# Stores of G's first group move from SyncE's DMA queue to ScalarE's

### What does this kernel compute?

```python
def attn(x):                       # x: (16, 4096, 1024), weights 1024 x 1024
    q = x @ Wq.T + bq; k = x @ Wk.T + bk; v = x @ Wv.T + bv
    s = q @ k.T / 32
    w = softmax(where(causal, abs(s), -inf))
    return (w @ v) @ Wo.T + bo

def ffn(x):
    return x @ quantize_int4(kernel) + bias + (x @ a) @ b     # rank 16

x = x + layernorm(attn(layernorm(x)))
x = x + layernorm(ffn(layernorm(x)))
```

### Which lines change?

SyncE no longer issues the four stores of G's first group between Wv's loads. ScalarE issues them behind its copies, as it already does for all later groups. Wv's loads from the third on keep waiting for the copies that the stores ahead of them waited for; what comes behind the last Wv load on SyncE (`boT`, four loads of x) no longer waits for the last two copies.

```diff
@@ a_steps
     for k in range(8):
         out.append(("WL", k, 0))
-        if k % 2:
-            out.append(("GS", k // 2))
     out.append(("BO",))
@@ scalar_a, kind "G"
-                if a and c % 2:
+                if c % 2:
                     s.wait_ge(g_ev, n + 1)
                     g_store(s, a, pr)
@@ merge_load
             if j == 0:
                 sp.wait_ge(castq_d, 16)
+                if k >= 2:
+                    sp.wait_ge(g_ev, k // 2 * 2)
             sp.wait_ge(castk_d, 16)
@@ sync_a
-            elif kind == "GS":
-                sp.wait_ge(g_ev, 2 * a + 2)
-                g_store(sp, 0, a)
```

### What did one profiled run look like?

One profiled execution on the slowest core, in us unless ns is written; L12 is line 12 of the kernel. 1 busy time (PEld: TensorE's weight loads), 2 busy tenths in 40 slices (PEclk: granted clock), 3 DMA queues, 4 the chain that ended last, 5 costly groups with the idle time before them and its releaser, 6 DMA issues.

```text
span 1708.6 us, 27689 instructions; the slowest of 8 cores (1705.9 to 1708.6 us)
## 1 busy us (share of the span) xinstructions
PE 1688.3 (99%) x8555; PEld 786.4 (46%) x8555; DVE 991.9 (58%) x1840; ACT 655.7 (38%) x855; POOL 314.4 (18%) x950
## 2 busy tenths in 40 slices
PE   7999999999999999999999999999999999999998
PEld 3544444444444444444444444444444444444443
DVE  4777775555413455555565666676666665554555
ACT  3543333333213343433343434444443343433351
POOL 0431111111000111121212222222222212111112
PEclk9999999999999999999999999999999999999999
DMA  9888889795231344554455465677654445434332
GB/s 298 275 233 224 222 222 253 199 263 148 63 104 38 68 99 128 126 143 116 127 139 121 125 172 146 178 210 210 178 124 120 124 123 125 116 90 113 98 89 84
DMA packets 347378, 257.69 MB, mean 151 GB/s; under 512 B 271777, under 2 KB 304929, under 8 KB 343138
## 3 DMA queue, kind: packets, MB, share of 16 engines
q1 hardware_dynamic: 301298, 177.52, 43.3%
q10 hardware_dynamic: 45936, 78.40, 13.5%
HBM read 122.70 MB, written 67.11 MB: 111 GB/s over the span
## 4 chain that ended last, share of the span: by engine, by line
PE 96%; DMA 2%; DVE 1%; issue 0%; ACT 0%; SPq 0%; POOL 0%; ACTq 0%; DVEq 0%; POOLq 0%
PE S L556 27%; PE O L578 26%; PE F L610 12%; PE S L477 11%; PE F L513 6%; PE O L513 6%; PE F L614 2%; DMA wst<-wk 1%; PE F L578 1%; PE O L499 1%; PE F L499 1%; DMA g_scr<-Gst 1%; PE X L590 1%; PE O L360 0%; PE F L360 0%
## 5 line engine op out<-in xcount | busy, mean ns | idle before, releaser
L556 PE MATMUL S<-hT,Gq 128*128 128x512 bf16 (+3 forms) x2240 | 452.8, 361 | 0.0
L578 PE MATMUL O<-V,PT 128*128 128x512 bf16 x2048 | 452.3, 379 | 0.1
L1050 ACT ACTIVATE SA<-S,cq 128x512 f32<-128x512 f32 (+3 forms) x288 | 186.1, 651 | 507.6 <-PE S L556 485.1
L556 PEld LDWEIGHTS S<-hT,Gq 128*128 128x128 bf16 x2240 | 215.2, 98 | 237.5
L578 PEld LDWEIGHTS O<-V,PT 128*128 128x128 bf16 x2048 | 200.2, 98 | 242.1 <-issue 1.3
L477 PE MATMUL S<-hT,M 128*128 128x512 bf16 x1024 | 231.1, 379 | 0.6 <-ACT Gst L1021 0.5
L610 PE MATMUL F<-W,h2T 128*128 128x512 bf16 x976 | 220.4, 379 | 0.2 <-DVE xr L888 0.2
L828 DVE TENSOR_REDUCE st<-SA 128x1 f32<-128x512 f32 (+3 forms) x288 | 175.2, 634 | 65.1 <-ACT SA L1050 57.9
L1059 ACT ACTIVATE P<-SA,st 128x1280 bf16<-128x1280 f32 (+13 forms) x104 | 142.3, 1369 | 68.6 <-DVE st L837 65.7
L477 PEld LDWEIGHTS S<-hT,M 128*128 128x128 bf16 x1024 | 99.8, 98 | 120.7 <-issue 1.5
L997 ACT ACTIVATE h<-xr,stA 128x1024 bf16<-128x1024 f32 x56 | 69.4, 1240 | 219.1 <-DVE junk L763 207.9
(11 more groups left out here) (145 smaller groups left out, 1353.2 us busy)
## 6 DMA issues: line engine op xcount, KB each, us to landing
xr<-x SPq DMA_DIRECT2D x124, 512.0 KB, 4.6
y<-xr ACTq DMA_DIRECT2D x63, 512.0 KB, 2.6
Gq<-g_scr SPq DMA_DIRECT2D x63, 256.0 KB, 3.1
g_scr<-Gst ACTq DMA_DIRECT2D x60, 256.0 KB, 3.3
h_scr<-hT SPq DMA_DIRECT2D x8, 1024.0 KB, 8.0
v_scr<-V ACTq DMA_DIRECT2D x8, 1024.0 KB, 8.6
hT<-h_scr ACTq DMA_DIRECT2D x8, 1024.0 KB, 5.1
V<-v_scr ACTq DMA_DIRECT2D x8, 1024.0 KB, 5.0
```

Source lines behind the costliest of these rows:

```text
L556: mm = t.matmul(out=SR[(j + 2) % 3][:, 0:wd], lhsT=gq(i)[:, dc * 128:(dc + 1) * 128], rhs=hT[:, sl * 4096 + dc * 512:sl * 4096 + dc * 512 ...
L578: mm = t.matmul(out=values_pair(i)[:, hh * 512:(hh + 1) * 512], lhsT=PT[:, (i % 2) * 4096 + blk * 128:(i % 2) * 4096 + (blk + 1) * 128], r ...
L1050: s.activation(out=SA[:, c * 512:c * 512 + wd], in_=SR[(j + 2) % 3][:, 0:wd], func=AF.Abs, bias=cq[:, seq * 32 + tile:seq * 32 + tile + 1] ...
```

### What were the times without the change?

| what | before |
|---|---|
| time, median of 3 runs | 1710.63 us (1710.02 to 1711.58) |
| profiled execution, its own time | 1710.19 us |
| span of its slowest core | 1708.6 us |
| TensorE busy | 1688.3 us (99%) |
| ScalarE busy | 655.7 us (38%) |
| VectorE busy | 991.9 us (58%) |
| SyncE's queue (q1) | 177.52 MB, 43.3% of 16 engines' span |
| ScalarE's queue (q10) | 78.40 MB, 13.5% of 16 engines' span |

### Faster or slower?

New time over old: 1.0079, so slower.

The changed kernel takes 1724.53 us (median of six runs, 1724.11 to 1725.15) against 1710.72 us for the kernel before on the same chip: a ratio of 1.0079, 95% interval 1.0068 to 1.009, or 13.8 us slower.

What follows compares the result with a forecast made beforehand. TensorE was taken to set the time; 0.53 us less for the gap and about 0.3 us more for ScalarE's stores gave 0.2 us less: 1710.4 us, range 1709.2 to 1711.8.

Steps and rivals of the forecast that it cites:

- ScalarE's queue has Wo's loads left to drain and then nothing else, so the later stores should land some microseconds sooner.: Stores of G's first group, moved off SyncE's queue: landing some microseconds sooner on ScalarE's should remove TensorE's 0.53 us wait.
- The 0.53 us gap: TensorE's idle time before its product at 78.01 us, put down to the third store's late landing; forecast to go.
- Wv sooner is worth nothing: Wv's casts end at 82.44 us, N's first product starts at 83.19 behind other TensorE work; earlier loads gain nothing.
- ScalarE's issues and waits, 0 to 0.5 us: ScalarE's four added stores take 2.4 us; three banks swallow most, leaving TensorE 0 to 0.5 us wait near 65 us.
- The strongest way to slower, held issues: ScalarE's stores held 1.5 us each from 55 to 65 us would slip TensorE some 4 us, to 1714.5; slower 0.04.

### Why was the prediction wrong?

The forecast was no change: 1710.4 us, 1709.2 to 1711.8. Measured were 1724.53 us against 1710.72. That is within the 2% that count as the same, to which the prediction gave 0.94, but only because the kernel is long: in the stretch that the change touches, a forecast 0.2 us less came out as 13.8 us more.

The main cause: the four stores consist of 512 pieces of 512 bytes each, and the DMA engines give the two queues turns packet by packet (a packet is such a piece, or a 4 KB row of a load). On ScalarE's queue, against 4 KB packets of Wv and then of `boT` and x on SyncE's, the stores and what is queued with them move at a fraction of the byte rate: 395 packets and 0.28 MB against 396 packets and 1.46 MB in the 5 us from 80 to 85. The third store lands 22.2 us after its issue, not 13.1. The copy that reuses its quarter of Gst waits for it, the three PSUM banks fill, and TensorE waits 10.1 us for copies, where it had waited 0.5. This is shown: with Wo's last four loads sent early on the other queue, the kernel took 5.9 us more than before (1718.54 us against 1712.66); when beside that the stores were cut into 2 KB pieces and nothing else, the waits were gone and it took 1710.73 and 1713.63 us against 1712.66. The pieces are not all of it. Cutting them alone left 4.0 and 7.8 us (1716.63 and 1720.44 against 1712.65), and moving Wo's loads alone took off 7.9 of the 13.8 us: each edit alone took off about half or somewhat more, and only both together took the loss away.

- **"ScalarE's queue has Wo's loads left to drain and then nothing else, so the later stores should land some microseconds sooner."** This step failed. It counted what stands ahead in the same queue, and took the queue for a lane of its own. The first store did land sooner, 6.3 us after its issue and not 9.6; the third, on which TensorE waits, took 22.2 us for 13.1. Both queues feed the same 16 engines, whose packets filled all of their time from 60 us on before the change (DMA share 1.03 from 60 to 65 us). The Trainium skill, page "DMA: Bandwidth & Descriptors", section "Queues, rings and completion order", says that each engine goes round the queues that have work, one packet at a time; the trace agrees, with 290 to 288 packets and 396 to 395, and its packets here are single rows and pieces. As the trace reads, the old place of the stores was the good one for the same reason: from 60 to 65 us it was SyncE's queue that was slowed by them (0.33 MB), while Wo, needed first, came in at 1.16 MB; later SyncE's queue was almost alone and the stores passed at full rate.
- **The 0.53 us gap was rightly put down to a store's landing** (of a quarter of Gst, where the prediction says half). That row was the warning. A landing already ended TensorE's wait, so every microsecond by which the landing came later would count once the banks were full. The prediction priced what an earlier landing would bring (0.53 us) and not what a later one would cost.
- **Wv sooner is worth nothing.** So it was, but Wv's last casts did not come sooner: they ended at 88.6 and not at 82.4 us, because GpSimd takes the last of them behind Wo's, and Wo's last load, on the slowed queue, was cast only at 83.64. The wait for copies, to 89.18, hid this.
- **ScalarE's issues and waits, 0 to 0.5 us.** Two short waits of TensorE near 63 and 66 us, 0.44 and 0.85 us, are of this kind. They are 1.3 of the 10.1 us, more than the term allowed, and it takes stores and loads together: the kernel before, with the loads and without the stores, has neither wait, and both are gone where ScalarE issues the four stores but no longer Wo's last four loads.
- **The strongest way to slower, held issues.** It exists: one issue was held 7.48 us. In the changed kernel it ended at 85.3, ahead of the landing at 88.3 that TensorE waited for, and so cost nothing by itself. When the copies were given a second tile and no longer waited for landings, the next store's issue was held 11.52 us, and the kernel still took 1722.39 us. A wait for a landing and a held issue are two faces of one queue that does not drain; taking one away brought out the other.
- **The clock.** The sum had no term for it. TensorE was busy 2.75, 2.64 and 0.82 us in the three stretches of 5 us from 75 to 90. Its granted clock was 1.00 (2.4 GHz) from 45 to 75 us; it averaged 0.81 and 0.84 in the first two and was 0.50 (1.2 GHz) from 85 to 95 us, where it was 1.00 before the change. TensorE was busy 5.6 us more in all. So a wait of some 10 us cost about 15.

What stays open: how the 10.1 us divide between packet turns against Wv and against x, and how much of what Wo's loads cost comes from standing ahead of the stores, how much from the time at which they run. With `boT` and x held until the stores had landed the loss fell from 13.8 to 3.6 us (1716.25 against 1712.65), which points to these for the larger part; but that edit also changes when all later loads run. The change itself lets `boT` and x go out earlier (66.98 and 67.57 us, not 68.71 and 72.30), a term that the prediction left out. No run puts them back to their old times alone; with larger pieces and Wo's loads moved they went out as early (66.31 and 67.25 us) and cost nothing that shows.

### What carries over to other kernels?

A second DMA queue is no second lane. Where both queues were full here, they shared the engines by packets, and the one with the small pieces got the small share of the bytes: 0.18 MB in 363 packets beside 1.32 MB in 366. Before a store is moved, compare the piece size of what it will stand against, not only what stands ahead of it in its queue, and ask whether its landing frees a buffer that someone is close to needing. Here the cure lay in the pieces and in the other loads on their queue, both together; a second buffer alone let the same slow queue hold the issue instead, and the kernel still took 1722.39 us.

### What did the runs show of the hardware?

- Where both queues stayed full, as far as can be told, the turns are strict: 366 to 363, 350 to 351, 378 to 379 and 396 to 395 packets in stretches of 5 us, with 4 KB rows on one queue and mostly 512-byte pieces on the other. Where SyncE's queue ran short the counts differ (137 to 376). Left almost alone, the same queue passed 1798 in 5 us.
- A store's issue can stop ScalarE for 7.48 or 11.52 us, where most take 0.37 to 0.41 us. Those times three or four stores of small pieces and Wo's last two loads had not yet landed on its queue; with Wo's last loads elsewhere and three such stores not landed, two issues took 1.89 and 0.97 us. That the queue was full was not measured by itself.
